# Four decoder layers on one core: scatters released one by one, zero writes moved between stages

### What is the reference?

```python
x = x + jnp.tanh(g_xattn[0]) * _L0_xattn_ref(_layernorm(x), ctx, ...)
x = x + jnp.tanh(g_ffn[0]) * _L0_ffn_ref(_layernorm(x), ...)
x = x + jnp.tanh(g_xattn[1]) * _L1_xattn_ref(_layernorm(x), ctx, mask)
x = x + jnp.tanh(g_ffn[1]) * _L1_ffn_ref(_layernorm(x), ...)
...
def _L1_ffn_ref(...):
    logits = h @ router_w.T
    probs = jax.nn.softmax(logits.astype(jnp.float32), axis=-1)
    top_vals, top_idx = jax.lax.top_k(probs, K)
    ...
    g = jnp.einsum('nh,ehi->eni', h, w_gate)
    u = jnp.einsum('nh,ehi->eni', h, w_up)
    y = jnp.einsum('eni,eih->enh', jax.nn.silu(g) * u, w_down)
    routed = jnp.einsum('enh,ne->nh', y, comb)
    shared = jax.nn.silu(h @ sh_gate) * (h @ sh_up) @ sh_down
    sg = jax.nn.sigmoid(h @ sh_gate_w)
    return (routed + sg * shared).reshape(orig)
```

### Which lines change?

Three of the zero writes are issued in stage 0, behind the loads of the first mixture's weights and after the tile they are written from has been cleared; stage 1 issues four, stage 2 five, stage 3 four. In the first two mixtures each scatter waits until a number of the shared expert's units have passed ScalarE: from unit 12 to unit 45 over the 64 scatters of the first, from unit 6 to unit 14 over the 18 of the second.

```diff
--- before.py
+++ after.py
@@ -248,9 +248,9 @@
             x_in = [sem(f"x_in{i}") for i in range(4)]
             ctx_in = [sem(f"ctx_in{i}") for i in range(4)]
             (cleared, gates_ready, own, cw_ready, based, beta_added, sums_done, sumT_ready, in_done, inT_ready,
-             s_done, s_copied, spread, summed, g_ready, x_ready, w_ready) = (
+             s_done, s_copied, spread, summed, g_ready, x_ready, w_ready, blank) = (
                 sem(n) for n in ("cleared", "gates", "own", "cw", "based", "beta", "sums", "sumT", "in", "inT",
-                                 "s", "sc", "spread", "summed", "g", "x", "w"))
+                                 "s", "sc", "spread", "summed", "g", "x", "w", "blank"))
             numbers_i = sb("numbers_i", [P, ROUTED], I32, st)
             lanes_i = sb("lanes_i", [P, 4], I32, st)
             base_i = sb("base_i", [P, NE], I32, st)
@@ -278,6 +278,8 @@
                     sp.dma_start(ctx[:, quarter(i)], io["ctx"][:, quarter(i)]).then_inc(ctx_in[i], 16)
                 sp.dma_start(ctxT[:], io["ctxT"]).then_inc(ctxT_loaded, 16)
                 load_experts(sp, 1)
+                sp.wait_ge(blank, 1)
+                write_zeros(sp, 0, 3)
 
             @block.scalar
             def _(act):
@@ -311,7 +313,7 @@
                 pool.wait_ge(cleared, 8)
                 nc.gpsimd.affine_select(out=ident[:], in_=ident[:], compare_op=ALU.not_equal, fill=1.0, base=0,
                                         pattern=[[-1, P]], channel_multiplier=1).then_inc(cleared, 1)
-                nc.gpsimd.memset(xs_wide[:], 0.0)
+                nc.gpsimd.memset(xs_wide[:], 0.0).then_inc(blank, 1)
                 nc.gpsimd.tensor_copy(numbers[:], numbers_i[:])
                 for i in range(4):
                     nc.gpsimd.tensor_scalar(lanes[:, i:i + 1], lanes_i[:, i:i + 1], TAG * i, None, ALU.add)
@@ -456,7 +458,7 @@
 
             @block.sync
             def _(sp):
-                write_zeros(sp, 0, 5)
+                write_zeros(sp, 3, 7)
 
             @block.gpsimd
             def _(pool):
@@ -560,7 +562,7 @@
                 sp.wait_ge(b_out, 48)
                 sp.wait_ge(b_parted, 7)
                 sp.dma_start(gbias[0:3], bias_rows).then_inc(b_back, 16)
-                write_zeros(sp, 5, 10)
+                write_zeros(sp, 7, 12)
                 sp.wait_ge(b_back, 16)
 
             @block.gpsimd
@@ -1993,6 +1995,7 @@
             of_group = lambda g, at: bank[3][:, at:at + NE * (groups[g][1] - groups[g][0])]
             PRE = [of_group(g, 0).rearrange("p (t e) -> p t e", e=NE) for g in range(len(groups))]
             CNT = [of_group(g, D).rearrange("p (e t) -> p e t", e=NE) for g in range(len(groups))]
+            send_from, send_units = {1: (12, 34), 2: (6, 32), 3: (0, 0)}[layer]
             ahead = NB // 2
             late_xT = row_space[:, 7 * D:8 * D].rearrange("p (c q) -> p c q", c=C)
             front_x = lambda b: xT[:, b % 2] if b < ahead else late_xT
@@ -2050,6 +2053,8 @@
                     if t in [g[0] for g in groups]:
                         pool.wait_ge(placed, 2 * [g[0] for g in groups].index(t) + 2)
                     for i in range(k):
+                        if layer < 3:
+                            pool.wait_ge(sh_gated, send_from + ((t - t0) * k + i) * send_units // 64)
                         pool.indirect_dma_start(out=slots_in, in_=xn_wide[:, t, :], in_offset=None,
                                                 out_offset=bass.IndirectOffsetOnAxis(ap=row_in[:, t, i:i + 1], axis=0)
                                                 ).then_inc(scattered, 16)
@@ -2063,7 +2068,7 @@
             @block.sync
             def _(sp):
                 if layer == 1:
-                    write_zeros(sp, 10, ZEROS)
+                    write_zeros(sp, 12, ZEROS)
                 held = sp.alloc_register(f"block{layer}")
                 blocks = slots_in.rearrange("(b p) d -> p b d", p=P)
```

### Where does the old version spend its time?

One profiled execution on the slowest core, in us unless ns is written; L12 is line 12 of the kernel. 1 busy time (PEld: TensorE's weight loads), 2 busy tenths in 40 slices (PEclk: granted clock), 3 DMA queues, 4 the chain that ended last, 5 costly groups with the idle time before them and its releaser, 6 DMA issues. The chain is left out here.

```text
span 1271.8 us, 25581 instructions
## 1 busy us (share of the span) xinstructions
PE 1065.2 (84%) x7222; PEld 795.0 (63%) x7223; DVE 753.6 (59%) x2787; ACT 489.4 (38%) x1309; POOL 610.0 (48%) x961
## 2 busy tenths in 40 slices
PE   4567699999999994799998889958888877799970
PEld 4455588877777773466665768834554545588860
DVE  6777444244444445677863655557778776555548
ACT  0046221213333331466654224414665542244430
POOL 5552007733333334655564415544663776456550
PEclk9998699999999997899998999976997987899995
DMA  9778982223333333111601125440000622466648
GB/s 394 231 236 252 340 270 107 106 73 94 107 106 109 108 106 107 56 63 51 241 10 52 60 78 161 146 169 1 2 2 2 255 95 86 120 164 166 161 124 319
DMA packets 92301, 169.45 MB, mean 133 GB/s; under 512 B 11102, under 2 KB 70750, under 8 KB 91230
## 3 DMA queue, kind: packets, MB, share of 16 engines
q1 hardware_dynamic: 72825, 114.71, 29.2%
q0 software_dynamic: 17664, 48.91, 10.6%
q10 hardware_dynamic: 1728, 4.79, 1.0%
HBM read 82.75 MB, written 85.61 MB: 132 GB/s over the span
## 5 line engine op out<-in xcount | busy, mean ns | idle before, releaser
L2236 PE MATMUL bank<-weights,xT 128*128 x832 | 240.7, 412 | 0.2 <-ACT xT L2330 0.2
L2059 POOL DMA_INDIRECT slots_out<-weights,y_rows x128 | 123.0, 961 | 122.3 <-DVE y_rows L2501 76.6
L2053 POOL DMA_INDIRECT slots_in<-xn_wide,row_in x110 | 106.9, 972 | 108.9 <-DMA slots_in<-xs_wide 50.2
L2236 PEld LDWEIGHTS bank<-weights,xT 128*128 128x128 f32 x832 | 142.4, 191 | 24.6 <-issue 0.7
L2059 POOL DMA_INDIRECT slots_out<-pack,y_rows x80 | 76.9, 962 | 142.2 <-DVE y_rows L2501 134.7
L2330 ACT COPY xT<-bank 128x256 f32<-128x256 f32 x208 | 77.5, 373 | 115.1 <-PE bank L2228 114.8
L2147 PE MATMUL bank<-xT,weights 128*128 128x256 f32 x416 | 104.9, 397 | 2.3 <-ACT xT L2294 2.3
L1471 PE MATMUL bank<-ctx,weights 32*128 32x256 f32 x512 | 79.7, 457 | 30.3 <-DVE weights L1627 24.6
L1544 ACT ACTIVATE weights<-bank 128x512 f32<-128x512 f32 x128 | 72.6, 596 | 61.0 <-PE bank L1479 60.9
L1627 DVE TENSOR_REDUCE weights<-bank 128x2 f32<-128x512 f32 x128 | 85.7, 681 | 15.6 <-PE bank L1471 15.1
L2478 DVE TENSOR_TENSOR weights<-weights,bank 128x128 f32<-128x128 f32 x128 | 36.8, 288 | 93.5 <-ACT weights L2334 93.4
(11 more groups left out here) (432 smaller groups left out, 2459.1 us busy)
## 6 DMA issues: line engine op xcount, KB each, us to landing
slots_in<-xs_wide SPq DMA_DIRECT2D x16, 2112.0 KB, 18.9
weights<-slots_in SPq DMA_DIRECT2D x96, 132.0 KB, 2.3
xs_wide<-slots_in SPq DMA_DIRECT2D x72, 132.0 KB, 2.2
weights<-slots_out SPq DMA_DIRECT2D x17, 512.0 KB, 11.7
rows<-slots_out SPq DMA_DIRECT2D x16, 512.0 KB, 3.3
weights<-in_l_gu SPq DMA_DIRECT2D x1, 7040.0 KB
pack<-slots_in SPq DMA_DIRECT2D x40, 132.0 KB, 2.1
weights<-in_l_gu SPq DMA_DIRECT2D x1, 4608.0 KB, 16.8
```

What stands on the lines that cost most here:

```text
L2053: pool.indirect_dma_start(out=slots_in, in_=xn_wide[:, t, :], in_offset=None, out_offset=bass.IndirectOffsetOnAxis(ap=row_in[:, t, i:i + 1 ...
L2059: pool.indirect_dma_start(out=slots_out, in_=y[:, n % U, :], in_offset=None, out_offset=bass.IndirectOffsetOnAxis(ap=y_rows[:, n % U:n % U ...
L2236: last = nc.tensor.matmul(out, xT[:, n.c % 2, c, :], flat(gu_w[:, ds(e, 1), c, :]), start=(c == 0), stop=(c == C - 1 and layer != 2))
```

### How fast was the old version?

| | |
|---|---|
| time, median of 3 runs | 1274.11 us (1273.7 to 1275.04) |
| the profiled execution: its time / its span | 1273.56 us / 1271.8 us |
| granted TensorE clock, mean | 0.924 |
| busy share PE / DVE / ACT / POOL | 84% / 59% / 38% / 48% |
| zero writes (L193) | 16 x 2112.0 KB, median 18.9 us from issue to landing |

### What did the forecast say?

The prediction took one stage boundary, masked attention to first mixture, where SyncE's zero writes come last, to bound the change: 1274.1 - 3.3, a few tenths back for extra waits, gives 1271.0 us, range 1267.5 to 1274.6.

### What happened to the run time?

New time over old: 1.0032, so close to no change.

The changed kernel took 1279.05 us, median of 13 runs (1275.33 to 1281.71), where the kernel before took 1274.11 in the same comparison: ratio 1.0032, 95% interval [1.0021, 1.0043]. A second comparison gave 1277.4 us (12 runs) against 1274.24, ratio 1.0023 [1.0015, 1.0032]. A ratio here is not the plain quotient of the two medians: the medians lie 4.9 and 3.2 us apart, the ratios give 4.1 and 2.9. So the change costs 3 to 5 us. The profiled execution took 1276.24 us, span 1274.5, mean granted clock 0.926.

What follows compares the result with a forecast made beforehand.

Steps and rivals of the forecast that it cites:

- the pacing: First mixture's scatters: last starts near 276 us, lands before 281.8, off the path; extra waits cost a few tenths of a us.
- The step that failed: Linear stage: four zero writes left, queue drains one write (about 6 us) earlier, bias load lands 4 to 6 us sooner.
- the whole forecast gain: End of masked attention: 3.3 us come off, and the mixture behind it shifts whole.
- the boundary: Masked attention's end to first mixture's first GpSimd instruction: costs about 0.3 us instead of 3.6 once SyncE issues until about 130.
- The way to a slower kernel: First stage: third zero write taken only after 72 us, linear stage 3 to 4 us late, about 1275 us; slower 0.10.

### Why was the prediction wrong?

The prediction was 1271.0 us, 3.3 faster; measured were 1279.05 against 1274.11, ratio 1.0032, and 1277.4 against 1274.24 in a second comparison.

**The main cause.** Three zero writes were added in stage 0, and stage 1 still issued four. Their backlog was not gone when stage 1 began, so the small bias load at the start of stage 2 stood behind more data than before: its use moved from 107.14 to 109.76 us. With it moved the start of stage 2's five zero writes (112.83 to 115.44), the end of SyncE's issuing (135.60 to 138.13), the meeting of the engines, and the first mixture, from 136.83 to 139.36: 2.53 us, and the later stages kept it. The zero writes alone, without the pacing, measured 1.0033 and 1.0027 of the kernel before, and their mixture started at 139.25 and 139.52. With two writes in stage 1 in place of four (the two moved to stage 3), and the pacing kept, the load was used at 99.54 and the mixture started at 133.90, and the ratio fell from 1.0032 to 1.0002.

**The step that failed.** The prediction held that stage 1, the linear stage, issues four zero writes in place of five, so that the queue drains one write earlier, the bias load behind it lands 4 to 6 us sooner, and stage 2's zero writes end sooner with it. It counted only the writes issued in stage 1 and so took the queue to be empty at its start. That is true of the kernel before, where no data moved between 65 and 70 us. In the changed kernel the second write of stage 0 held SyncE for 51.96 us behind the weights, the third was issued until 70.70, and the queue did not run empty until the bias load had passed: in each microsecond from 70 to 107 us 202 to 354 GB/s moved, and the load's data was used at 109.76. Kernel before, then the changed one (columns: stretch, length, busy time and count of PE, PEld, DVE, ACT and POOL, granted clock, DMA share, GB/s):

```profile
0.00:72.15 72.15, 33.15 (x112) 27.02 (x113) 51.66 (x158) 2.95 (x7) 39.34 (x68) 1.00 0.77 276
65.00:70.00 5.00, 0.00 (x0) 0.00 (x0) 4.93 (x19) 0.00 (x0) 1.03 (x2) 1.00 0.00 0
104.00:105.00 1.00, 0.87 (x5) 0.82 (x5) 0.86 (x5) 0.52 (x3) 0.00 (x0) 0.50 1.09 338
...
106.00:107.00 1.00, 1.00 (x8) 0.84 (x7) 0.88 (x5) 0.51 (x3) 0.00 (x0) 0.93 0.10 23
```

```profile
0.00:72.15 72.15, 33.15 (x112) 27.03 (x113) 51.35 (x158) 2.95 (x7) 39.38 (x68) 1.00 0.93 327
65.00:70.00 5.00, 0.00 (x0) 0.00 (x0) 4.74 (x18) 0.00 (x0) 0.70 (x3) 1.00 1.07 343
104.00:105.00 1.00, 1.00 (x6) 1.00 (x6) 0.21 (x1) 1.00 (x4) 0.00 (x0) 0.50 0.79 239
...
106.00:107.00 1.00, 1.00 (x8) 0.67 (x6) 1.00 (x5) 1.00 (x4) 0.00 (x0) 1.00 0.67 202
```

By 72.15 us, where stage 1's first zero write is issued, the changed kernel had moved 23.6 MB (327 GB/s) and the kernel before 19.9 MB (276 GB/s). The 3.7 MB between them are zeros, so of stage 0's 6.5 MB of zeros 2.8 MB, 1.3 writes, were still to be moved. That makes 5.3 writes ahead of the bias load, not four. At 6.4 us each (2,112 KB at 340 GB/s; the kernel before moved 336 to 343 in each microsecond from 80 to 105 us) they would end near 106 us. In the kernel before, five writes whose data began to move near 73.5 (102 GB/s on the average of 70 to 75 us) would by the same count end near 105.5. So the count takes away the whole forecast gain, but it gives only 0.5 of the 2.6 us by which the load came later. Most of the rest lies at the end of the queue, where the last zeros were written slowly: from 104 to 105 us the kernel before moved 338 GB/s and from 106 to 107 us 23, the changed kernel 239 and 202, with its 16 DMA engines busy to a share of 0.79 and 0.67. Between 45 and 50 us, while weights were still moving, its DMA engines had been busy to a share of 1.03 where the kernel before shows 0.67. Whether the two belong together, and why the last zeros were slow, is not shown. Forecast was a load 4 to 6 us earlier than before; it came 2.6 later.

That the bias load waited for the zero writes ahead of it is seen in its landing: its 16 KB, issued at 97.69, took 12.0 us to land behind the zero writes (8.8 in the kernel before), and in the two kernels with two writes in stage 1, where the queue had run empty (0 GB/s from 97 to 98 us in both), its data was used 1.7 and 3.0 us after it was issued.

**What held.** That the end of stage 2 hangs on SyncE's issuing is shown: with no zero write in that stage the mixture started at 134.39 us, with the bias load just as late (110.56), and the kernel measured 0.9999 [0.999, 1.0009] in place of 1.0032. That the queue ahead of the bias load sets where that issuing ends is shown too. The kernel with two writes in stage 1, six in stage 3 and no pacing comes closest to what the prediction took the change to do: five zero writes ahead of the load, begun earlier, so that the load was used 6.2 us earlier than before. It measured 1272.43 us against 1274.24, ratio 0.9982 [0.9971, 0.9993]; its mixture starts at 134.02, 2.8 us earlier.

**A term that was too large.** The prediction took the boundary to cost 0.3 us once SyncE is done in time, without a row for it. In the three kernels where SyncE was done in time GpSimd's idle time there was 1.09 us, so of the 3.61 us before at most 2.5 could come off and not 3.3.

**The way to a slower kernel** that the prediction named, at about 1275 us, had the right writes and the wrong effect: the queue would take stage 0's third write only after 72 us, and stage 1 would start 3 to 4 us late. That write was taken by 70.70, and stage 1's first write was issued at 72.15, even 0.4 us earlier than before. What stage 0's writes cost was the place in the queue 25 us later.

**The pacing** was forecast to cost a few tenths, its last scatter starting near 276 us. In the trace it started at 277.75, 6.7 us ahead of the slot loads, and TensorE waited for the same addition of VectorE as before. The medians say no more than this: the pacing alone 1.0016 [1.0005, 1.0028], in the first mixture only 1.0009 [0.9997, 1.0022] and in the second only 1.0005 [0.9996, 1.0015], neither clear of 1; with two zero writes in stage 1, 1.0002 [0.999, 1.0014] with it and 0.9982 [0.9971, 0.9993] without, each against the kernel before in another comparison; with the changed zero writes, no difference (1.0032 and 1.0023 with, 1.0033 and 1.0027 without). The pacing alone and the pair with two writes in stage 1 speak for a cost of about 2 us, the pair with the changed zero writes for none. No trace shows a wait that would be its mechanism. This stays open, and so do the last 0.4 to 1.7 us by which the kernels with the changed zero writes lie above their 2.5 us of boundary.

**What blurs the traces** is TensorE's clock. In all eleven traces TensorE restarted after the boundary at a granted clock of 0.50. The changed kernel, whose TensorE restarts at 140.7 us (columns: stretch, length, busy time and count of PE, PEld, DVE, ACT and POOL, granted clock, DMA share, GB/s):

```profile
140.70:155.90 15.20, 14.12 (x59) 12.66 (x60) 6.80 (x25) 5.26 (x12) 0.00 (x0) 0.50 1.10 341
155.90:161.10 5.20, 4.23 (x23) 3.22 (x22) 2.65 (x15) 1.40 (x4) 0.00 (x0) 0.93 1.09 341
```

With two writes in stage 1 and the pacing kept, where it restarts at 135.3:

```profile
135.30:155.90 20.60, 19.10 (x73) 16.40 (x74) 8.64 (x33) 6.02 (x14) 0.00 (x0) 0.50 1.09 341
155.90:161.10 5.20, 4.74 (x27) 3.93 (x26) 1.65 (x12) 1.40 (x4) 0.00 (x0) 0.95 1.09 339
```

The second started its mixture 5.5 us earlier and had its full clock at the same time, 156.4 against 156.6 us as the means of 0.95 and 0.93 over 5.2 us give it (from 156 to 157 us the mean was 0.79 and 0.69, before that 0.50 and after it 1.00 in both). From TensorE's restart to the first tile of the routed experts it took 149.5 us, the first 147.3. The eleven traces fall into two groups here: 147.0 to 147.3 us (the kernel before, the changed one twice, the zero writes alone twice) and 149.3 to 149.7 us (the six others: four with the pacing of the first mixture, one with that of the second only, and one without any). The pacing alone has 149.7 with a restart at 138.0, the kernel before 147.0 with a restart at 138.2. So one trace can give back or take 2.5 us here, and only medians compare the kernels; the trace tells where a boundary lies, not what the kernel gains by it. Whether the timed runs of a kernel fall into the two groups as its traces do is not known.

### What carries over to other kernels?

A transfer put into an idle stretch was not free here, where a small load stood behind it in the queue: with three writes in stage 0 and four in stage 1 the first mixture started 2.53 us later. Follow the queue from the first added write to the next small load that something waits for, and count everything between them, whichever stage issued it. The bytes did not give the whole cost here: by them the load would have come 0.5 us later, and it came 2.6 later. Where all engines meet at the end of a stage, an engine that only issues transfers counts like any other: look at when its last issue ends. Here the first two writes after a pause held SyncE for 0.39 and 1.9 to 2.0 us, the ones behind them for 6.1 to 7.3 us each, and one behind the weights for 52 us. Put bulk writes where nobody's next step stands behind them: with two of them moved from ahead of the bias load to stage 3, its data was used 1.7 us after its issue in place of 12.1. Issuing such a load ahead of the bulk writes, or from another engine, was not tried here.

### What did the runs show of the hardware?

SyncE's queue took two zero writes (2,048 rows of 1,056 bytes each) in 2.41 us when empty (0 GB/s from 65 to 70 us, the first write at 72.57), and in the kernel before and the changed one each later write held SyncE for 6.0 to 7.3 us (4.8 to 4.9 where it was the first of a stage that began over a working queue), about the 6.4 us in which one is moved at 340 GB/s. Behind the inputs and weights the first was taken in 1.25 us and the second held SyncE 51.96 us. So the issuing was short beside the 6.4 us of moving for the first two writes after a pause (0.39 and 1.96 us in stage 1 of the kernel before), and about as long as the moving for the later ones (6.0 to 7.3 us).

The granted clock was 0.50 for at least the first 15.2 us after TensorE restarted in one trace, with TensorE busy 14.1 us of them, and for at least 20.6 us in another, with TensorE busy 19.1; it rose within the next microsecond in both (mean 0.69 and 0.79 from 156 to 157 us, then 1.00). Two executions of the very same kernel differed by 3.4 us of span, 3.3 of it lost in the second mixture, where the clock rose later and fell once more. It fell, to a mean of 0.66 from 721.5 to 726.5 us, behind two stretches of 5 us in which TensorE was busy 3.60 and 3.77 us; in the other execution the same two stretches (4.04 and 3.10 us) were not followed by a fall (1.00).
